# Expert rows split into f16 parts and turned by transposing DMAs, residual rows added by an accumulating DMA

## The edit

The normalised rows are now scaled by 16 in the last Newton step and written in place; ScalarE copies them to f16 (high part) and GpSimd (VectorE for the first group) subtracts to get the low part. Both parts lie side by side in one row of 1 KB, which is scattered. TensorE turns these f16 parts for the router and attention (8 f16 transposes for 4 f32 ones). In the expert rounds SyncE loads each tile with a transposing DMA, so that TensorE's turn and the two split passes are gone and the skew is three steps instead of four; the buffer comes free when gate and up are done. The stores to `y_d` are issued by GpSimd instead of SyncE. The residual is no longer added in attention: ScalarE, instead of VectorE, writes `base` without it, and in the last stage a DMA issued by GpSimd adds the rows of `x` to the loaded group in SBUF, ahead of that group's gathers.

```diff
-    xs_d = nc.dram_tensor("xs_d", (DRAM_TILES * P, H), F32, kind="Internal").ap()
+    xs_d = nc.dram_tensor("xs_d", (DRAM_TILES * P, 2 * H), F16, kind="Internal").ap()
...
             def tile_in(i, u):
                 sp.reg_load(tile_row, trow[0:1, bass.ds(i * U + u, 1)])
-                sp.wait_ge(tx_ps, i * U + u + 1)
-                sp.dma_start(xg[:, u], xs_v[...]).then_inc(xg_in[u], 16)
+                if not isinstance(i, int) or i:
+                    sp.wait_ge(gu_ps, (i - 1) * U + u + 1)
+                sp.dma_start_transpose(out=xg[:, u], in_=xs_v[...])\
+                  .then_inc(xg_in[u], 16)
...
+            def rows_split_lo(gp):
+                pool.wait_ge(split_hi, gp + 1)
+                nc.gpsimd.tensor_tensor(xn[gp % 3][:, :, 1], xin[gp % 2], xn[gp % 3][:, :, 0], ALU.subtract)\
+                  .then_inc(split_lo, 1)
+                pool.wait_ge(split_lo, gp + 1)
...
-            pool.wait_ge(base_done, B)
             pool.wait_ge(te_done, 1)
...
+            with pool.Fori(0, SLOT_TILES // U) as i:
+                for u in range(U):
+                    pool.wait_ge(y_done[u % 2], i * (U // 2) + u // 2 + 2)
+                    nc.gpsimd.dma_start(y_v[i * U + u], yb[:, u]).then_inc(ys_done[u], 16)
...
             for g in range(NG):
+                pool.wait_ge(base_in[g % 3], 16 * (g // 3 + 1))
+                nc.gpsimd.dma_start(yout[:, g % 3], x_v[g], accum_op=ALU.add).then_inc(added[g % 3], 16)
                 for t in range(TT):
...
+            def rows_split_hi(gp):
+                act.wait_ge(xn_done, gp * TT + TT)
...
+                nc.scalar.copy(xn[gp % 3][:, :, 0], xin[gp % 2]).then_inc(split_hi, 1)
...
+            def base_rows(n):
+                act.wait_ge(wo_ps, n + 1)
+                if n >= 1:
+                    act.wait_ge(bs_done, 16 * n)
+                nc.scalar.activation(base..., bank[BANK_X[1]][:, :], ACT.Copy, scale=1.0 / XW)\
+                  .then_inc(base_done, 1)
...
-            def rows_hi(n, u):
-                act.wait_ge(tx_ps, n + 1 + U)
-                nc.scalar.activation(xgh[:, u % 2], bank[u % 2][:, 0:2 * P], ACT.Copy, scale=XS).then_inc(xgh_done, 1)
...
-            def rows_lo(n, u):
-                dve.wait_ge(xgh_done, n + 1)
-                V.scalar_tensor_tensor(xgl[:, u % 2], bank[u % 2][:, 0:2 * P], XS, xgh[:, u % 2], ALU.mult,
-                                       ALU.subtract).then_inc(xgl_done, 1)
...
-            def base_rows(n):
-                dve.wait_ge(xres_in, 16 * (n + 1))
...
-                V.scalar_tensor_tensor(base.rearrange("p t h -> p (t h)"), bank[BANK_X[1]][:, :], 1.0 / XW,
-                                       xres.rearrange("p t h -> p (t h)"), ALU.mult, ALU.add).then_inc(base_done, 1)
...
-            def rows(n, u, rounds):
+            def gate_up(n, u, rounds):
+                off = columns_of(u)
                 pe.wait_ge(xg_in[u], rounds * 16 + 16)
-                pe.wait_ge(xgl_done, n + 1)
-                for c in range(KC):
-                    last = nc.tensor.transpose(bank[u % 2][:, c * P:(c + 1) * P], xg[:, u, c * P:(c + 1) * P], idf[:, :])
-                last.then_inc(tx_ps, 1)
...
                 three(bank[2 + u % 2][:, 0:GU],
-                      [((xgh[:, u % 2, c * P:(c + 1) * P], xgl[:, u % 2, c * P:(c + 1) * P]),
+                      [((xg[:, u, c], xg[:, u, KC + c]),
                         [w[:, bass.ds(off + c * GU, GU)] for w in (whi, wlo)]) for c in range(KC)]).then_inc(gu_ps, 1)
```

More of the change, by code:

```diff
@@ L173, in build @@
         stage1, a = view(0, [EW], home=sh_lo)
-        xin0, a = view(a, [TT, H], home=sh_lo)
+        xin0, _ = view(a, [TT, H], home=sh_lo)
+        slotf, b = view(a, [TILES * TOPK], home=sh_lo)
+        over, b = view(b, [TILES * TOPK], home=sh_lo)
+        gap, b = view(b, [TILES * TOPK], home=sh_lo)
+        a += TT * H
         s4, a = view(a, [TILES], home=sh_lo)
@@ L195, in build @@
         assert 2 * a <= W_F - W_L
-        xres, a = view(0, [QT, H])
-        base, a = view(a, [QT, H])
+        base, a = view(QT * H, [QT, H])
         qT, a = view(a, [NBUF, 8, S], F16)
@@ L268, in build @@
         xn_done = sem("xn_done")
+        split_hi = sem("split_hi")
+        split_lo = sem("split_lo")
         xt_ps = sem("xt_ps")
@@ L342, in build @@
         base_in = [sem(f"base_in{i}") for i in range(3)]
+        added = [sem(f"added{i}") for i in range(3)]
         g_ps = sem("g_ps")
@@ L381, in take @@
                     return
-                steps[k](*((n, (u - k) % U, r) if k == 3 else (n, (u - k) % U)))
+                steps[k](*((n, (u - k) % U, r) if k == 2 else (n, (u - k) % U)))
             for i in range(peeled):
                 for u in range(U):
-                    for k in range(4):
+                    for k in range(3):
                         take(i, u, k)
@@ L391, in expert_rounds @@
                 for u in range(U):
-                    for k in range(4):
+                    for k in range(3):
                         take(i, u, k)
-            for u in range(3):
-                for k in range(4):
+            for u in range(2):
+                for k in range(3):
                     take(last, u, k)
@@ L401, in _ @@
             for s, n in ((wlo_done, 2),
-                         (tx_ps, U), (xgl_done, 2), (h_done, 2), (htl_done, 2), (y_done[0], 1), (y_done[1], 1),
-                         *((s, 16) for s in ys_done)):
+                         (h_done, 2), (htl_done, 2), (y_done[0], 1), (y_done[1], 1)):
                 sp.sem_inc(s, n)
@@ L440, in _ @@
             tile_row = sp.alloc_register("tile_row")
-            xs_v, y_v = (d.rearrange("(j p) h -> j p h", p=P) for d in (xs_d, y_d))
+            xs_v = xs_d.rearrange("(j p) h -> j p h", p=P)
             def tile_in(i, u):
                 sp.reg_load(tile_row, trow[0:1, bass.ds(i * U + u, 1)])
-                sp.wait_ge(tx_ps, i * U + u + 1)
-                sp.dma_start(xg[:, u], xs_v[sp.snap(tile_row, min_val=0, max_val=DRAM_TILES - 1)]).then_inc(xg_in[u], 16)
+                if not isinstance(i, int) or i:
+                    sp.wait_ge(gu_ps, (i - 1) * U + u + 1)
+                sp.dma_start_transpose(out=xg[:, u], in_=xs_v[sp.snap(tile_row, min_val=0, max_val=DRAM_TILES - 1)])\
+                  .then_inc(xg_in[u], 16)
             for n in range(-1, B + 3):
@@ L499, in _ @@
                 base_load(g)
[L501 to L507, removed]
+            with sp.Fori(1, SLOT_TILES // U) as i:
                 for u in range(U):
                     tile_in(i, u)
[L510 to L513, removed]
             for g in range(NG):
@@ L574, in _ @@
                     weights_lo(n)
+                if n % 2 and (n + 3) // 2 < NG:
+                    rows_split_lo((n + 3) // 2)
                 if n >= 0 and n % 2 == 0:
@@ L595, in _ @@
             step(nc.gpsimd.tensor_copy(slotf, slot[:, :]))
+            assert moved == 1
             for e in range(1, E):
@@ L606, in _ @@
             step(nc.gpsimd.tensor_copy(slot[:, :], slotf))
+            assert moved == MOVES
+            y_v = y_d.rearrange("(j p) h -> j p h", p=P)
+            with pool.Fori(0, SLOT_TILES // U) as i:
+                for u in range(U):
+                    pool.wait_ge(y_done[u % 2], i * (U // 2) + u // 2 + 2)
+                    nc.gpsimd.dma_start(y_v[i * U + u], yb[:, u]).then_inc(ys_done[u], 16)
             for u in range(U):
-                pool.wait_ge(ys_done[u], 16 * SLOT_TILES // U + 16)
+                pool.wait_ge(ys_done[u], 16 * SLOT_TILES // U)
             for g in range(NG):
+                pool.wait_ge(base_in[g % 3], 16 * (g // 3 + 1))
+                nc.gpsimd.dma_start(yout[:, g % 3], x_v[g], accum_op=ALU.add).then_inc(added[g % 3], 16)
                 for t in range(TT):
@@ L630, in rows_turned_hi @@
                 act.wait_ge(xt_ps, gp * KC + c + 1)
-                nc.scalar.activation(xhi[:, c, gp * GT:(gp + 1) * GT], src[:, :], ACT.Copy, scale=XS).then_inc(xhi_done, 1)
+                nc.scalar.copy(xhi[:, c, gp * GT:(gp + 1) * GT], src[:, 0:GT]).then_inc(xhi_done, 1)
+            def rows_split_hi(gp):
+                act.wait_ge(xn_done, gp * TT + TT)
+                if gp >= 3:
+                    act.wait_ge(xt_ps, 2 * (gp - 3) + 2)
+                    act.wait_ge(scat[(gp - 3) % 2], 256 * ((gp - 3) // 2 + 1))
+                nc.scalar.copy(xn[gp % 3][:, :, 0], xin[gp % 2]).then_inc(split_hi, 1)
             def weights_hi(e):
@@ L717, in outputs_hi @@
                 nc.scalar.activation(ohi.rearrange("p k t -> p (k t)"), bank[BANK_X[0]][:, :], ACT.Copy).then_inc(ohi_done, 1)
+            def base_rows(n):
+                act.wait_ge(wo_ps, n + 1)
+                if n >= 1:
+                    act.wait_ge(bs_done, 16 * n)
+                nc.scalar.activation(base.rearrange("p t h -> p (t h)"), bank[BANK_X[1]][:, :], ACT.Copy, scale=1.0 / XW)\
+                  .then_inc(base_done, 1)
```

(59 more changed lines are left out.)

77 lines of the change are left out of this document (28 added, 49 removed).

## What the kernel has to compute

```python
# x: (16, 256, 256) f32, 4096 tokens of 256 features
xn = layernorm(x)
# attention: 16 heads of 16, key/value rank 128, ALiBi bias, causal
out = x + attention(xn) + ffn(xn)
# ffn: 16 experts of inner size 176, top 4 of a softmax router; a shared one of 704
topk_w, topk_idx = top_k(softmax(xn @ gate_w.T), 4); topk_w /= topk_w.sum()
sparse = sum over experts e of  (silu(xn @ Wg[e].T) * (xn @ Wu[e].T)) @ Wd[e].T * combine[:, e]
shared = ((silu(xn @ Sg.T) * (xn @ Su.T)) @ Sd.T) * sigmoid(xn @ sv.T)
```

## The kernel as it stood

| what | value |
|---|---|
| median of 3 runs | 1083.23 us (1078.55 to 1089.75) |
| the profiled execution: its own time | 1080.13 us |
| its span | 1078.3 us |
| mean granted TensorE clock | 0.872 |
| busy: PE, DVE, ACT, POOL | 816.9, 614.6, 456.3, 376.7 us |
| DMA | 137.05 MB, mean 127 GB/s |

### One profiled run, no edit

How to read it: one execution, slowest core, us unless ns; L and a number is a source line. 1 busy time by engine, 2 the same in 40 slices (tenths; PEclk the granted TensorE clock), 3 DMA queues, 4 the chain that set the end, 5 groups by cost and what they waited for, 6 DMA issues and landing times.

```text
span 1078.3 us, 23414 instructions
## 1 busy us (share of the span) xinstructions
PE 816.9 (76%) x7274; PEld 510.0 (47%) x7275; DVE 614.6 (57%) x1645; ACT 456.3 (42%) x1025; POOL 376.7 (35%) x448
## 2 busy tenths in 40 slices
PE   2455858585858567277799999999999619887987
PEld 1233535353535344033566666666665305554544
DVE  5544747574657546164566666666665207664667
ACT  2244636364636334053455555555554113222322
POOL 3565555445454513700700000000001755665630
PEclk9777979787878878578899999999999859998999
DMA  8553646454545534513533333343432323343421
GB/s 244 144 153 126 162 141 166 137 155 148 152 145 129 161 93 134 155 57 122 169 111 123 124 125 126 126 126 124 124 122 90 102 82 106 119 122 104 123 74 40
DMA packets 115843, 137.05 MB, mean 127 GB/s; under 512 B 12800, under 2 KB 99712, under 8 KB 115776
## 3 DMA queue, kind: packets, MB, share of 16 engines
q1 hardware_dynamic: 100944, 97.32, 30.5%
q0 software_dynamic: 13968, 38.55, 11.5%
q10 hardware_dynamic: 864, 0.28, 0.2%
HBM read 75.15 MB, written 60.82 MB: 126 GB/s over the span
## 4 chain that ended last, share of the span: by engine, by line
PE 55%; another core or an unknown queue 18%; DVE 9%; issue 8%; ACT 4%; DMA 3%; SPq 1%; ACTq 0%; DVEq 0%
PE bank L1192 35%; PE bank L1507 3%; PE bank L1522 3%; PE bank L1350 3%; DVE arena L987 3%; PE bank L1278 2%; PE bank L1301 2%; PE bank L1535 1%; PE bank L1534 1%; PE bank L1292 1%; DMA arena<-in_jrow 1%; ACT arena L670 1%; DVE arena L1034 1%; DVE arena L1148 1%
## 5 line engine op out<-in xcount | busy, mean ns | idle before, releaser
L1192 PE MATMUL bank<-whi,arena 128*128 (+1 forms) x1376 | 342.6, 305 | 63.1 <-DVE arena L1148 38.0
L616 POOL DMA_INDIRECT arena<-y_d,slot x128 | 129.4, 1011 | 373.1 <-DMA y_d<-arena 296.2
L1192 PE MATMUL bank<-wlo,arena 128*128 (+1 forms) x688 | 209.5, 304 | 0.0
L1192 PEld LDWEIGHTS bank<-whi,arena 128*128 128x128 f16 x1376 | 140.2, 102 | 138.0 <-DVE arena L1148 44.1
L987 DVE TENSOR_REDUCE arena<-bank 128x2 f32<-128x512 f32 (+1 forms) x192 | 123.9, 684 | 129.7 <-remote 79.9
L670 ACT ACTIVATE arena<-bank 128x512 f32<-128x512 f32 x192 | 105.4, 592 | 166.6 <-remote 98.1
L790 ACT ACTIVATE arena<-bank 128x512 f32<-128x512 f32 (+1 forms) x48 | 28.6, 595 | 181.8 <-PE bank L1192 94.4
L1192 PE MATMUL bank<-xhi,whi 128*128 128x512 f16 (+1 forms) x272 | 98.1, 361 | 7.2 <-issue 3.7
L1192 PE MATMUL bank<-xlo,whi 128*128 128x512 f16 (+1 forms) x272 | 97.5, 358 | 4.7 <-issue 4.6
L1192 PE MATMUL bank<-xhi,wlo 128*128 128x512 f16 (+1 forms) x272 | 97.1, 357 | 5.1 <-issue 5.1
L1278 PE MATMUL bank<-arena 62*128 62x256 f16 (+1 forms) x512 | 72.2, 269 | 31.6 <-DVE arena L987 19.7
(11 more groups left out here) (181 smaller groups left out, 1432.1 us busy)
## 6 DMA issues: line engine op xcount, KB each, us to landing
arena<-xs_d SPq DMA_DIRECT2D x144, 128.0 KB, 2.0
y_d<-arena SPq DMA_DIRECT2D x144, 128.0 KB, 1.9
qk_d<-arena SPq DMA_DIRECT2D x96, 128.0 KB
arena<-qk_d SPq DMA_DIRECT2D x64, 192.0 KB
whi<-in_wall SPq DMA_DIRECT2D x8, 608.0 KB
wlo<-in_wall SPq DMA_DIRECT2D x8, 608.0 KB
arena<-in_x SPq DMA_DIRECT2D x16, 256.0 KB
base_d<-arena SPq DMA_DIRECT2D x16, 256.0 KB
```

Source lines behind the costliest of these rows:

```text
L616: nc.gpsimd.indirect_dma_start(yg[:, g % 2, t, k * H:(k + 1) * H], None, y_d, bass.IndirectOffsetOnAxis(slot[:, j:j + 1], 0))\
L1192: last = mm(dst, a, b, start=start and n == 0, stop=stop and n == 3 * len(pairs) - 1, **more)
```

## A guess before measuring

The prediction took TensorE to bind the expert rounds, where the change mainly acts, and summed 1083 - 32 (rounds) + 2 (attention) + 7 (last stage) = 1060 us, 8 times in 10 between 1036 and 1105 us.

## Timing with the edit

The edit cost 2.5% of the run time.

The changed kernel takes 1110.27 us (median of 10 runs, 1100.41 to 1116.73) against 1082.43 us of the kernel before in the same runs: the ratio is 1.0246, with a 95% interval of 1.0202 to 1.029. It is slower by 2.5%. The profiled execution took 1105.24 us, its span is 1103.5 us and its mean granted clock 0.865.

The account below looks back on a forecast made before the run.

Parts of the forecast that it names:

- TensorE binds the rounds, and 32 us of transposes go: Expert rounds: TensorE busy 295.21 of 304.00 us; removing two f32 transposes, about 0.22 us a tile over 144 tiles, saves 32 us.
- The transposing DMA sustains a tile in under 1.9 us: Expert rounds: assumed, with no row for its price, that the transposing load sustains one tile in under 1.9 us.
- The strongest way to the other side: Expert rounds: transposing DMAs at 2.5 us each make 360 us instead of 304, about 1145 us; slower by over 1% had 0.24.
- Attention at +2 us: Attention: added ScalarE and GpSimd passes, against cheaper TensorE row transposes and VectorE losing the base pass, net +2 us.
- The last stage at +7 us: Last stage: gathers queue behind a 512 KB accumulating DMA and its wait; first two groups some 5 us, +7 us in all.
- The stores on GpSimd at no cost: Stores moved to GpSimd's queue, one a tile, stay within its slack; no term in the sum.

## Looking back

### Why the prediction was wrong

**What decided.** The main cause of the slower kernel is that the expert rounds gave nothing back for the work taken from TensorE, because TensorE's own sequencer holds them: before each tile's inner turn it loads the next tile's column offset from SBUF into a register, and in the changed kernel TensorE stands still for it. With these loads alone taken out of the rounds, the rounds went from 312.6 to 285.9 us and the kernel from 2.5% slower to level with before (ratio 0.9946, 0.9895 to 0.9998). With nothing gained there, the costs in the other stages, +13.4 us in attention and +8.8 us in the last stage, were left as the result. Of the 50 us between the forecast of 1060 us and the 1110 us measured, 34 us lie in the rounds, 11 us in attention and 2 us in the last stage.

**TensorE binds the rounds, and 32 us of transposes go.** It was read rightly that the two f32 transposes of a tile cost about 0.22 us (0.247 in the mean) and that they went. The step that failed is that TensorE binds the rounds with 295.21 busy us of 304.00, and so that the 32 us are "all on the path, since nothing else is nearly as busy". Busy time was compared among the engines, and the sequencer that feeds TensorE has no busy share in it. The distance from the last gate matmul to the inner turn rose from 0.163 to 0.407 us, which took back 0.244 us a tile; the pitch went from 2.100 to 2.141 us instead of to 1.88. The traces split the 0.244 us into three parts: the load itself became longer (0.303 to 0.414 us in the mean, 0.11 us), two of the sequencer's instructions stand between its end and the turn instead of one (0.17 us before, 0.26 us after, so 0.09 us), and it begins 0.27 instead of 0.31 us ahead of the last gate matmul (0.04 us). That the load begins later, with less work queued ahead of it, is the smallest part. The change cannot be said to slow the load in itself: its shortest duration stayed at 0.296 us.

The kernel before was not bound by TensorE's work alone either. Matmuls that nothing holds start 0.149 us apart in gate and up (six a tile) and 0.109 us apart elsewhere (nine a tile with the row transposes), which makes 1.88 us a tile, and the pitch was 2.10: 0.22 us a tile was already lost. The share of 97% busy hides it, since the matmuls' modelled durations of 0.27 to 0.31 us overlap. The sign was in the profile before: between 600 and 780 us the weight loads ahead of the row transposes and of the inner turn (L1507, L1522) had idled 8.6 and 14.9 us for "issue". This loss was recovered as well where both the loads and the transposing DMA were taken out of the changed kernel: the rounds were then 66.6 us shorter than in the kernel before, more than twice the 32 us. The kernel before was not run without its loads, so that they alone held it is not shown.

That the sequencer needs more time for a tile than TensorE does is seen at the start of the rounds in the changed kernel. TensorE had waited there, and so the load ahead of the first of these inner turns began 1.72 us ahead of the last gate matmul, the next ones 1.41 us and 0.43 us ahead, and the turns follow at 1.66 us, as with both the loads and the transposing DMA taken out. By the next tile, whose turn came 2.36 us later, the lead was down to 0.27 us, and there it stayed:

```profile
546.73 0.38 PE L1523 MATMUL bank<-idf,arena 128*128 128x128 f32 x2
...
548.38 0.38 PE L1523 MATMUL bank<-idf,arena 128*128 128x128 f32 x2
...
550.04 0.40 PE L1523 MATMUL bank<-idf,arena 128*128 128x128 f32 x2
```

Why so many loads became slow stays open. Taking SyncE's loads out left TensorE's at a mean of 0.413 us, moving the stores from GpSimd to ScalarE left them at 0.406 us, and a plain DMA in place of the transposing one brought them to 0.359 us, half of the way back to 0.303; the last two were not tried together. The Trainium skill, in DMA: Bandwidth & Descriptors, section Latency and other measured facts, gives about 600 ns as the floor of such a load; this case's traces have 296 to 763 ns in the rounds, so the shortest is half of that floor, and the measurement decides.

**The transposing DMA sustains a tile in under 1.9 us.** This was an assumption, and it was slightly wrong: with TensorE's loads out of the way SyncE issued one tile every 1.964 us, without waiting for a buffer, and TensorE waited for it. The issue takes 1.19 us, against 0.33 us for a plain one. It was not what held the rounds: a plain DMA alone brought the pitch only from 2.141 to 2.086 us. The strongest way to the other side in the prediction, 2.5 us for each transposing DMA and 1145 us (its own terms add up to 1148), did not happen; the kernel became slower by another road. Both caps taken away together gave a pitch of 1.663 us, rounds of 244.1 us and a kernel 3.8% faster than before (0.9554 to 0.9692), so neither the passes of ScalarE and VectorE nor the stores held them above that. The Trainium skill, in Advanced Engine Details and Errata, section X-Bar Transpose (TRN2), says that transposing DMAs are as fast as regular ones; here the transfer of 128 KB landed 2.9 us after its issue began against 2.1 us for a plain one. Counted from the end of the issue both took 1.7 to 1.8 us, so for the transfer the trace agrees, and the whole difference is the issue.

**Attention at +2 us.** The term was mis-sized: it measured +13.4 us. The prediction summed work of engines that were not full and left out order: ScalarE stands waiting for GpSimd's normalising, mostly for 0.6 us and once for 5.1 us, 9.1 us in all, then copies for 1.04 us, with the exponentials behind it. With that copy on GpSimd attention ended at 502.0 us, against 511.1 us in the changed kernel and 514.7 and 517.1 us in two other runs on the same chip, and 497.7 us in the kernel before. The kernel stood at 1.0133 (1.007 to 1.0197) instead of 1.0246. That one run shows the largest part of the term; the rest, with the residual part of the change in it, is not taken apart.

**The last stage at +7 us.** It measured +8.8 us in the profiles of the two kernels, so the size was near. The reason given, gathers queued behind accumulating DMAs, is only partly borne out. GpSimd did wait 14.7 us in two places for the loaded base, and each accumulating DMA cost it about 1.43 us of issue. Undoing the whole residual part gained about 1%, but the stage's length in the profile did not come down with it (268.3 us, against 268.6 to 275.3 us in the other runs on those chips). That the size was near is therefore in part luck.

**The stores on GpSimd at no cost.** This held: with them on ScalarE the ratio was 1.0214 (1.0149 to 1.028), an interval that holds the changed kernel's 1.0246.

### What to carry to other kernels

A busy share near 100% does not show that an engine's work sets the pace. Compare the distances between the starts of its instructions with those of neighbours that nothing holds. Where its sequencer loads registers in the loop, look at the idle time put to "issue" ahead of each step and at the records of the register loads before taking work off that engine. Fewer such loads, or several tiles' offsets loaded at once, would shorten the sequencer's part; this was not tried here. Count a DMA's issue time on its queue, with the register load in front of it, as a pitch of its own. In stages where engines run in a fixed order, a pass moved to a half-idle engine costs the waiting in front of it as well as its own duration: here 9.1 us of waiting beside seven further passes of 1.04 us.

### What the runs showed of the hardware

- Issuing a transposing DMA of 128x512 f16 occupied SyncE for 1.19 us, a plain one of the same 128 KB 0.33 us. With the register load in front, one tile came every 1.964 us. From the end of the issue to landing both took 1.7 to 1.8 us.
- A register load from SBUF took 0.30 us on TensorE's sequencer in the middle of the rounds of the kernel before (297 to 311 ns) and up to 0.76 us in the changed kernel and its variants. Its mean was the same with SyncE's loads taken out (0.413 us after 0.414 us) and with the stores on ScalarE (0.406 us). SyncE's own register loads took 0.29 us at the most in the rounds with plain DMAs and the stores on GpSimd, and up to 0.65 us with transposing ones.
- A copy of 128x1024 f32 values to f16 took 1.04 us on ScalarE and the same on GpSimd.
- At a granted clock of 1.00 TensorE reached 100.00 busy us of 100.00 with 1.66 us a tile once neither the load nor the transposing issue stood in its way. A busy share of 97% went with 2.10 us a tile where its own matmuls, at the distances that they have undisturbed, needed 1.88 us.
